# Elu ahead of the shares and masks, kept rows on other queues, one run of zeroing, and no drain behind the branch

## The diff under test

- VectorE's Elu of a graph stands in chunk 2 behind the row shares of that step, ahead of the shares of layer 1 (moved to chunk 3) and of the mask conversions; ScalarE's part goes to chunk 2 too.
- VectorE converts 3 masks of each graph, where it converted 4; ScalarE converts 5, two of them in chunk 0 and none in chunk 7.
- `sorted_y` is zeroed in one run behind the load of the last adjacency, where it was spread over six graphs.
- The kept rows leave SyncE's block loop: five graphs are kept ahead of it, three on ScalarE's queue.
- GpSimd's last four gathers for graph 1 go to the start of layer 2, with a semaphore of their own.
- The block of layer 3 gets a GpSimd drain at its end; the block in the branch taken loses it.

```diff
-BY_VECTOR = 4
+BY_VECTOR = 3
...
-                    clear(range((b - 2) * CLEARED // (B - 2), (b - 1) * CLEARED // (B - 2)))
+                    if b == LAST:
+                        clear(range(CLEARED))
                 keep(LAST)
                 sp.wait_ge(kept, 16 * B)
+                for b in range(1, LAST - 1):
+                    for h in range(2):
+                        sp.wait_ge(x_added[h], b + 1)
+                    sp.dma_start(kept_x[b, :, :], X[:, b * N:(b + 1) * N]).then_inc(kept, 16)
...
-                    if RING < k < RING + B:
-                        keep_x(k - RING)
                 for k in range(NB - 6, NB):
                     store(k)
-                sp.wait_ge(x0_done, X0_MEANS)
-                keep_x(0)
                 sp.wait_ge(kept, 16 * 2 * B)
...
                 for t in range(NT):
                     if 40 + t <= NB:
                         pool.wait_ge(turned, 40 + t)
-                    gather(1, t)
+                    if t < NT - 2:
+                        gather(1, t)
...
+                    if b == LAST - 1 and h == 0:
+                        pe.wait_ge(table_step, TAKEN)
...
                     b, c = g // NT, g % NT
-                    if c == 3 and b >= 1:
-                        grown(b - 1)
                     relu(g)
                     if g >= 1:
                         prob(g - 1)
...
+                    if c == 2 and b >= 1:
+                        grown(b - 1)
                     if c == 3 and b < LAST:
                         copy_h(b + 1, 2)
-                    if BY_VECTOR <= c < NT and b < LAST:
-                        convert(b + 1, c)
+                    if b < LAST:
+                        for t in (((), (), (), (3,), (4,), (5,), (6, 7), ()) if b == 0 else ((3, 4), (), (), (), (5,), (6,), (7,), ()))[c]:
+                            convert(b + 1, t)
...
+                    if k in (RING + E, RING + E + 2):
+                        keep_x(LAST - 1 + (k - RING - E) // 2)
+                    if k == JOIN + NT + 1:
+                        act.wait_ge(x0_done, X0_MEANS)
+                        keep_x(0)
...
                     b, c = g // NT, g % NT
-                    if c == 3 and b >= 1:
-                        elu(b - 1)
                     shift(g)
                     if g >= 1:
                         share(g - 1)
+                    if c == 2 and b >= 1:
+                        elu(b - 1)
...
-                    if c == 2 and b >= 2:
+                    if c == 3 and b >= 2:
                         shares(b - 2)
...
-                        for t in (((), (), (), (0, 1), (2, 3), (), (), ()) if b == 0 else ((0, 1), (), (2, 3), (), (), (), (), ()))[c]:
+                        for t in (((), (), (), (0, 1), (2,), (), (), ()) if b == 0 else ((0, 1), (), (2,), (), (), (), (), ()))[c]:
                             convert(b + 1, t)
...
+                for t in range(NT - 2, NT):
+                    gather1(t)
                 for b in range(B):
...
-                            if k == 0 and b == 1:
-                                dve.wait_ge(early, 32 * 2 * NT)
+                            if k == 0 and b == 1 and t >= NT - 2:
+                                dve.wait_ge(rest_gathered, 16 * 4)
+                            elif k == 0 and b == 1:
+                                dve.wait_ge(early, 16 * 2 * (2 * NT - 2))
...
-            block = ctx.enter_context(nc.Block(no_gpsimd_drain=search))
+            block = ctx.enter_context(nc.Block())
...
         with nc.Else():
             with ExitStack() as ctx:
-                block = ctx.enter_context(nc.Block())
+                block = ctx.enter_context(nc.Block(no_gpsimd_drain=True))
```

More of the change, by code:

```diff
@@ L501, in store @@
                                  YB[:, k % RING, 0:tiles_of(k), :]).then_inc(yb_stored[k % 2], 16)
[L503 to L506, removed]
                 def late(n):
@@ L1037, in tail_row, with keep_x @@
                                         zero[:, :].rearrange("p (t d) -> p t d", d=P)).then_inc(tail_rows, 16)
+                def keep_x(b):
+                    for h in range(2):
+                        act.wait_ge(x_added[h], b + 1)
+                    nc.scalar.dma_start(kept_x[b, :, :], X[:, b * N:(b + 1) * N]).then_inc(kept, 16)
                 def copy_bx(k):
@@ L1621, in gather @@
                                                      ).then_inc(gathered[t // NT], 16)
-                pool.wait_ge(early, 32 * 2 * NT)
+                pool.wait_ge(early, 16 * 2 * (2 * NT - 2))
                 for q in range(2):
@@ L1949, in one_kind @@
                  "ft_ready", "joined"))
-            barred = either("barred")
+            barred, rest_gathered = either("barred"), either("rest_gathered")
             raw_ready, raw_kept = either("raw_ready"), either("raw_kept")
@@ L2019, in gather, with gather1 @@
                                                          ).then_inc(gathered[t // 2], 16)
+                def gather1(t):
+                    for k in range(2):
+                        at_ = 2 * NT + k * NT + t
+                        nc.gpsimd.indirect_dma_start(y1[:, k * NT + t, :], None, sorted_y,
+                                                     bass.IndirectOffsetOnAxis(ap=ROW_I[:, at_:at_ + 1], axis=0)
+                                                     ).then_inc(rest_gathered, 16)
                 def root(b):
@@ L2692, in _ @@
                 def _(pool):
-                    by_software = [shared_sems[f"gathered{k}"] for k in range(4)]
+                    by_software = [shared_sems["rest_gathered"], *(shared_sems[f"gathered{k}"] for k in range(4))]
                     for s in (*shared_sems.values(), *last_sems.values()):
```

## The program it belongs to

```python
x = x + elu(attention(h) @ h)      # layer 0: h = LN(x) @ W, leaky relu of f1 + f2, softmax over axis 1, mask adj > 0
x = x + moe(LN(x))                 # layer 1: top 2 of 8 experts, 128 -> 256 -> 128, gelu
x = x + edge_attention(LN(x))      # layer 2: scores (x * a_k) @ x.T, mask adj == k, k = 1..4, softmax
x = x + experts(LN(x))             # layer 3: 8 experts of three 128x128 layers, weighted by a softmax of the mean features
```

## The kernel as it stood

| | before |
|---|---|
| time, median of 3 | 1109.36 us (1108.39 to 1111.3) |
| profiled execution | 1109.42 us |
| its span | 1107.7 us |
| PE busy | 1024.3 us, 92% |
| DVE busy | 754.5 us, 68% |
| ACT busy | 738.8 us, 67% |
| POOL busy | 380.1 us, 34% |

### Profiler output for the unedited kernel

The page is one execution under the profiler, slowest core; times in us unless marked ns, Lnnn a source line. Parts: engine busy times, 40 slices in busy tenths (PEclk is TensorE's granted clock), DMA queues, the critical chain, the costliest instruction groups (busy, mean ns, idle before and its releaser), DMA issues. The chain is left out here.

```text
span 1107.7 us, 20068 instructions
## 1 busy us (share of the span) xinstructions
PE 1024.3 (92%) x6404; PEld 743.3 (67%) x6445; DVE 754.5 (68%) x2204; ACT 738.8 (67%) x1144; POOL 380.1 (34%) x470
## 2 busy tenths in 40 slices
PE   4898988887997989799999999999999999999995
PEld 4566665554665778488888888885566666666665
DVE  4888898786553365588899989754446666666534
ACT  4888777776653556578888888876655656556550
POOL 4135778887570504456656562110000000000000
PEclk9999999999999999899999999999999999999998
DMA  9978988732276754333323332202015545545101
GB/s 310 351 277 296 400 322 298 246 113 83 71 253 239 200 181 133 103 87 89 88 84 90 91 92 62 59 11 77 1 58 172 170 148 176 171 145 178 39 10 32
DMA packets 81099, 166.29 MB, mean 150 GB/s; under 512 B 11246, under 2 KB 37468, under 8 KB 79964
## 3 DMA queue, kind: packets, MB, share of 16 engines
q1 hardware_dynamic: 72220, 147.10, 39.6%
q0 software_dynamic: 8192, 16.79, 5.0%
q10 hardware_dynamic: 576, 1.05, 0.3%
HBM read 110.24 MB, written 54.66 MB: 149 GB/s over the span
## 5 line engine op out<-in xcount | busy, mean ns | idle before, releaser
L2442 PEld LDWEIGHTS eY<-Vo,dGW 128*128 128x128 f32 x1024 | 132.5, 192 | 54.1 <-issue 52.8
L604 POOL DMA_INDIRECT sorted_x<-V,AT_I x128 | 125.9, 983 | 57.6 <-issue 36.8
L793 PE MATMUL O<-Y,HS 128*128 128x512 f32 x256 | 130.4, 630 | 12.8 <-DVE Vo L1167 12.7
L2442 PE MATMUL eY<-Vo,dGW 128*128 128x128 f32 x1024 | 134.3, 276 | 0.2
L2425 PE MATMUL eU<-XTN,V 128*128 128x512 f32 x256 | 130.9, 594 | 0.8 <-PEq L2329 0.8
L2433 PE MATMUL eU<-H,V 128*128 128x512 f32 x256 | 131.1, 594 | 0.0
L2017 POOL DMA_INDIRECT W<-sorted_y,ROW_I x96 | 96.7, 1008 | 70.2 <-remote 25.3
L2525 ACT ACTIVATE H<-eU,bn 128x512 f32<-128x512 f32 x128 | 99.5, 777 | 25.5 <-PE eU L2425 16.2
L2118 PEld LDWEIGHTS f_O<-f_XN,f_PT 128*128 128x128 f32 x896 | 106.8, 192 | 12.7 <-DVE X L2229 10.4
L2118 PE MATMUL f_O<-f_XN,f_PT 128*128 128x128 f32 x896 | 109.8, 276 | 3.8 <-DVE X L2229 2.2
L2622 DVE TENSOR_TENSOR dGW<-H,WBC 128x512 f32<-128x512 f32 x80 | 55.2, 692 | 82.5 <-PE eY L2442 82.3
(11 more groups left out here) (331 smaller groups left out, 2056.1 us busy)
## 6 DMA issues: line engine op xcount, KB each, us to landing
XTN<-in_adj SPq DMA_DIRECT2D x64, 512.0 KB, 7.5
entries<-in_adj SPq DMA_DIRECT2D x64, 512.0 KB, 3.5
masks<-NMW SPq DMA_DIRECT2D x8, 2048.0 KB
f_MK<-masks SPq DMA_DIRECT2D x60, 256.0 KB, 2.8
sorted_y<-zero SPq DMA_DIRECT2D x36, 256.0 KB
NMW<-sorted_x SPq DMA_DIRECT2D x25, 256.0 KB
sorted_y<-NMW SPq DMA_DIRECT2D x25, 256.0 KB, 2.6
X<-in_x SPq DMA_DIRECT2D x8, 512.0 KB, 9.0
```

The source lines that it names most:

```text
L604: g_.indirect_dma_start(sorted_x, bass.IndirectOffsetOnAxis(ap=AT_I[b % 2][:, kt:kt + 1], axis=0), XR[b % 2][:, t * P:(t + 1) * P], None). ...
L793: pe.matmul(O[:, h * HALF:(h + 1) * HALF], HS[:, g % 3, :], Y[:, g % 4, h * HALF:(h + 1) * HALF], start=False, stop=(c == NT - 1)).then_in ...
L2442: i = pe.matmul(Y[q][:, t * P:(t + 1) * P], GW[:, j % 2, t * P:(t + 1) * P], Vo[:, e * P:(e + 1) * P], start=(e == 0 and t == 0), stop=(e ...
```

## Timing with the edit

Faster: a run takes 1.6% less time than it did.

The changed kernel took 1090.56 us (median of 3 runs, 1090.14 to 1093.56) against 1109.36 us: a ratio of 0.9835, 95% interval 0.9809 to 0.9862, so 18.8 us faster.

A forecast was written before the change was run, and what follows sets the result against it. TensorE's own waits were taken to set the attention stage's pace. About 10 us there, 2 at the switch and 2 from the drain make 14 us, less 1 to 2 us for ScalarE's load: 1097 us, range 1086 to 1106.

The forecast's parts named there:

- the main step: Attention stage: Elu moved ahead and last mask moved to chunk 6 give about 10 us, half of the 20.5 us ceiling.
- the kept rows: Stage switch: kept rows of graph 0 no longer follow the last store, counted within the switch's about 2 us.
- the load on ScalarE: Attention stage: one more conversion per graph on ScalarE, two back to back in chunk 0, costs 1 to 2 us.
- Zeroing in one run: Behind the last adjacency load: moves 9.4 MB into a stretch with DMA to spare; counted as nothing.
- The drain: End of the kernel: run earlier where GpSimd idles, it may save 2 us of the 10 us after the last store.
- The switch: Stage switch: four gathers leave GpSimd's path, but VectorE works to 446.2 us, so only about 2 us come off.
- The feared outcome: Attention stage: two conversions in chunk 0 delay the relu 2.3 us in 7 graphs, 16 us, giving about 1112 us.

## Looking back

### Why the time lay in the range although the main step failed

The forecast was 1097 us in a range of 1086 to 1106; the kernel took 1090.56 us. The direction was right. The sum got there with terms of the wrong size, and the largest one was wrong: that the time lay in the range was in part luck, as a gain that the forecast did not have took the place of one that did not come.

**The main cause of the gain is SyncE's block loop in layer 1, not layer 0.** In the kernel before, SyncE stored a kept graph between two loads of blocks of sorted rows. With the kept rows alone put back on SyncE the kernel took 1101.73 us against 1092.12 us for the changed kernel run again, so their move carries 9.6 us, about half of the gain; 7.6 us of that stand in layer 1 (161.5 us against 153.9). TensorE needs about 4 us for a block; SyncE took 5.7 us from load to load with a kept graph between and 4.3 us without, and waited only 0.5 us of 24 itself. So TensorE waited 6.9 us for blocks. The prediction counted the kept rows only at the switch to layer 2 and had no term for layer 1, and no reason for leaving it out. The Trainium skill (DMA: Bandwidth & Descriptors, section "Issuing engines are not separate DMA queues") says that starting transfers from several engines saves only the sequencer's time to start them, usually small beside the transfer. The trace agrees on what is saved: SyncE's turn from load to load became 1.4 us shorter, while the loads did not become faster (TensorE had a block 2.7 us after the issue of its load before, and a load landed after 2.7 us in the changed kernel). Here that was not small, since that sequencer paced the stage.

**The step that failed: Elu and masks were to give 10 us, half of the 20.5 us that TensorE waited for them.** With both put back as they were the kernel took 1093.19 us, 1.1 us above the changed kernel's 1092.12: they give next to nothing. The waits did vanish, as forecast (12.7 us for the Elu became 1.0, 7.8 us for the masks fell out of the list). But ScalarE's two conversions in chunk 0 take 2.17 us, the copy of the next graph's rows stands behind them, and TensorE waited 11.7 us for it. A wait of 3.1 us for GpSimd is new as well, and in sum TensorE's waits in layer 0 fell only from 25.1 to 22.8 us. The forecast named the load on ScalarE and took 1 to 2 us off for it; it looked for the delay at the relu, and most of it came out at the copy. The masks alone are a loss: with the old masks and the Elu ahead the kernel took 1088.09 us, 4.0 us less, and these waits summed to 18.6 us. The Elu's place alone, with the old masks, is worth 5.1 us (1093.19 less 1088.09, from two calls; 4.5 us when each is taken against the kernel before in its own call). With the new masks it is worth 0.6 us (1092.75 with the Elu alone put back), inside the spread.

**Zeroing in one run was to count for nothing.** With it spread over the graphs again the kernel took 1094.86 us, 2.7 us more, with ranges that just overlap, and layer 0 took 252.7 us instead of 248.2. With old Elu and old masks it made no difference there: layer 0 took 250.1 us with the one run of zeroing and 250.3 us in the kernel before, where it was spread. The conversions in chunk 0 need their adjacency earlier, and with the zeroes in the way ScalarE waited 1.7 us for it and TensorE up to 4.4 us for the copy behind it. These waits are only part of the 4.5 us in layer 0; another part is TensorE's granted clock, which was near 0.5 behind three of the waits for the copy there and behind one in the changed kernel run again. How the 4.5 us divide was not shown.

**The drain was sized at 2 us and is worth more.** The mechanism was right: run at the end of layer 3's block, where GpSimd idles, it costs nothing seen (layer 3 took 348.3 us before and 348.4 after). With the drain alone put back behind the branch, the tail from layer 3's last matmul to the end took 11.7 us instead of 7.1 and the kernel 1097.82 us: 4.6 us by the tail, 5.7 us by the times.

**The switch was to give 2 us and gave 3.6.** After the change VectorE's last rows set its end, as forecast: they were ready at 436.9 us, and SyncE's last store, which needs them, was issued by 437.4. But what had ended last before was SyncE, which waited 2.8 us for the last kept graph to land, until about 450 us, and not GpSimd's last gather, which ended at 448.2. The forecast had named both and counted by the gathers. With the kept rows put back and the four gathers still moved, the switch took 5.8 us of the former 6.3. GpSimd was done at 441.5 us in that run, and layer 2 began only at 448.2, so there the gathers were not what it waited for. The gathers were not put back alone.

The feared outcome, two conversions in chunk 0 that hold up the relu by 16 us and give 1112 us, came only in part. The new masks did add to VectorE's wait for the relu: it was 20.9 us after the change and 16.1 us with the old masks put back. The larger price was the 11.7 us at the copy, against the 20.5 us removed.

The parts add up to 9.6 + 5.7 + 2.7 + 1.1 = 19.1 us, near the 17.5 us between the kernel before and the changed one in the same call (1109.63 less 1092.12). They were undone one at a time, in two calls on two chips. Taken against the kernel before in each call, they are 10.3, 6.3, 3.4 and 1.1 us, 21.1 in all, and the loss by the masks is 3.4 us instead of 4.0. So 2 to 4 us are not assigned, and the order of the parts stands in either reckoning.

### What to carry to other kernels

Ask of a queue that issues transfers what one turn of its loop takes, and compare it with the turn of the engine that it feeds: SyncE at 5.7 us against TensorE at 4 us was the bound, although the DMA engines were busy for only 0.76 of the time in that loop (328 to 352 us). When waits of TensorE are taken away by giving another engine work, look at everything that stands behind this work in its order, not only at the next instruction. And undo the parts of a mixed change one at a time: here one part, the masks, cost about 4 us within a change that gained 18.8.

### What the runs showed of the hardware

A GpSimd drain behind the last block, on an engine with no work for over 300 us, still held the end: SyncE's wait at the last barrier was 8.0 us with it and 3.4 us without.

At the switch to layer 2 TensorE's granted clock was 0.50 (1.2 GHz, the lower of its two levels) from 450 to 455 us after 6.08 us of idling in the kernel before. In the kernel after it stayed at 1.00 behind 2.43 us of idling; in the same kernel run again it was 0.67 from 437 to 440 us behind 2.4 us. The first four matmuls of layer 2 took 3.75 us before and 1.96 us after. In layer 0 the outcome of one and the same wait varied too: behind 2.7 us of waiting for the copy at 56 us the clock was 1.00 in two profiles of the changed kernel, and 0.50 with only the drain put back, which leaves layer 0's code as it is.
